# The last expert's second group in two halves of 256 rows, and its last four half steps tile by tile

### Which function is being tuned?

```
x = x + attention(layernorm(x), ctx)
xn = layernorm(x)
probs = softmax(xn @ gate_w)                       # (4, 1024, 8)
top_p, top_idx = top_k(probs per expert, 256)      # 256 tokens of each batch entry
h = gelu(xn[top_idx] @ w1[e])                      # 256 -> 1024
y = (h @ w2[e]) * top_p                            # 1024 -> 256
out = x;  out[top_idx] += y                        # for each of the 8 experts
```

### Which lines change?

Only the last expert changes. Its steps 8 to 15, which were group 1 with 512 rows each, become sixteen half steps 8 to 23 (`steps_of`, `part`): 8 to 15 are the eight chunks for rows 0 to 255 of group 1 (tiles 0 and 1), 16 to 23 are the eight chunks for rows 256 to 511 (tiles 2 and 3). In a half step `ff1` has six matmuls of 256 columns, `gelu` and the two instructions of `split_h` work on 128x256, and `ff2` has six matmuls. `y_rows` of group 1 is called twice, for tiles 0 and 1 after half step 15 and for tiles 2 and 3 after half step 23. Tile 3 adds up in `bank[2]` (`y_tile`), so that tiles 2 and 3 no longer share a bank. The last four half steps (20 to 23) are issued by `last_rows`: both remaining `ff1`, then the matmuls of tile 2 and of tile 3 in the order below, with a new semaphore `tile_done` after each of the two tiles. POOL's and SP's programs are the same.

```diff
+        def steps_of(last):
+            return ST + HC if last else ST
+
+        def part(s, last):
+            if last and s >= HC:
+                n = UT // 2
+                at = (s - HC) // HC * n
+                return 1, s % HC, slice(at, at + n), n
+            return s // HC, s % HC, slice(0, UT), UT
+
+        def y_tile(g, i, last):
+            if last and g == 1 and i == NL - 1:
+                return bank[2][:, 0:C]
+            return bank[4 + 2 * g + i // 2][:, (i % 2) * C:(i % 2 + 1) * C]
...
-                act.activation(hraw[s % 2][:], bank[s % 2][:], ACT.Gelu).then_inc(gelu_done, 1)
+                act.activation(hraw[s % 2][:, 0:width], bank[s % 2][:, 0:width], ACT.Gelu).then_inc(gelu_done, 1)
...
+                for i in range(lo, hi):
+                    if last and g == 1 and i >= NL // 2:
+                        act.wait_ge(tile_done, i - NL // 2 + 1)
+                    elif i % 2 == 0:
                         act.wait_ge(bank_done, (NL // 2) * (NU * e + g) + i // 2 + 1)
...
                     if s % HC == HC - 1:
-                        y_rows(s // HC, e)
+                        if last and s >= HC:
+                            half_of = (s - HC) // HC
+                            y_rows(1, e, last, half_of * NL // 2, (half_of + 1) * NL // 2)
+                        else:
+                            y_rows(s // HC, e, last, 0, NL)
...
-                        t = pe.matmul(bank[s % 2][:], w[:, j, k, :], xx[g][:, k, :], start=(m == 0), stop=(m == 5))
+                        t = pe.matmul(bank[s % 2][:, 0:width], w[:, j, k, :], xx[g][:, k, cols], start=(m == 0), stop=(m == 5))
...
+            TAIL = 4
+
+            def last_rows(e, steps):
+                a, b, c, z = range(steps - TAIL, steps)
+                ff1(c, ST * e + c, e, True)
+                ff1(z, ST * e + z, e, True)
+                for s in (a, b, c):
+                    pe.wait_ge(h_split, ST * e + s + 1)
+                    ff2_tile(s, NL - 2, True)
+                for s in (a, b):
+                    ff2_tile(s, NL - 1, True)
+                pe.wait_ge(h_split, ST * e + z + 1)
+                ff2_tile(z, NL - 2, True).then_inc(tile_done, 1)
+                for s in (c, z):
+                    t = ff2_tile(s, NL - 1, True)
+                t.then_inc(tile_done, 1)
...
-                dve.tensor_copy(hhi[s % 4][:], hraw[s % 2][:]).then_inc(h_hi, 1)
+                dve.tensor_copy(hhi[s % 4][:, 0:width], hraw[s % 2][:, 0:width]).then_inc(h_hi, 1)
```

More of the change, by code:

```diff
@@ L276, in build @@
         bank_done = sem("bank_done")
+        tile_done = sem("tile_done")
         y_ready = sem("y_ready")
@@ L568, in x_part, with gelu @@
                 act.activation(xhi[g][:, k], bank[src][:], ACT.Copy).then_inc(x_hi, 1)
-            def gelu(s, n):
+            def gelu(s, n, last):
+                width = part(s, last)[3]
                 act.wait_ge(ff1_done, n + 1)
@@ L573, in gelu, with y_rows @@
                     act.wait_ge(h_split, n - 1)
-                act.activation(hraw[s % 2][:], bank[s % 2][:], ACT.Gelu).then_inc(gelu_done, 1)
-            def y_rows(g, e):
-                act.wait_ge(pcol_ready, 2 * e + g + 1)
+                act.activation(hraw[s % 2][:, 0:width], bank[s % 2][:, 0:width], ACT.Gelu).then_inc(gelu_done, 1)
+            def y_rows(g, e, last, lo, hi):
+                if lo == 0:
+                    act.wait_ge(pcol_ready, 2 * e + g + 1)
                 if g == 0:
                     act.wait_ge(settled, e + 1)
-                for i in range(NL):
-                    if i % 2 == 0:
+                for i in range(lo, hi):
+                    if last and g == 1 and i >= NL // 2:
+                        act.wait_ge(tile_done, i - NL // 2 + 1)
+                    elif i % 2 == 0:
                         act.wait_ge(bank_done, (NL // 2) * (NU * e + g) + i // 2 + 1)
-                    act.activation(ysb[g][:, i, :], bank[4 + 2 * g + i // 2][:, (i % 2) * C:(i % 2 + 1) * C],
-                                       ACT.Copy, scale=pcol[g][:, i:i + 1]).then_inc(y_ready, 1)
+                    act.activation(ysb[g][:, i, :], y_tile(g, i, last), ACT.Copy,
+                                   scale=pcol[g][:, i:i + 1]).then_inc(y_ready, 1)
             for k in range(KC):
                 x_part(0, k, k + 1, 2 - k)
-            gelu(0, 0)
-            gelu(1, 1)
+            gelu(0, 0, False)
+            gelu(1, 1, False)
             def expert(e, last):
-                for s in range(ST):
+                for s in range(steps_of(last)):
                     if s in (1, 2):
@@ L611, in expert @@
                         w2_part(j, 0)
-                    if s + 2 < ST or not last:
-                        gelu(s + 2, ST * e + s + 2)
+                    if s + 2 < steps_of(last) or not last:
+                        gelu(s + 2, ST * e + s + 2, last)
                     if s % HC == HC - 1:
-                        y_rows(s // HC, e)
+                        if last and s >= HC:
[3 more added lines that the diff above has]
+                            y_rows(s // HC, e, last, 0, NL)
             run_experts(act, expert)
@@ L769, in turn_rows, with ff1 @@
                 t.then_inc(xg_turned, 1)
-            def ff1(s, n, e):
-                g, j = s // HC, s % HC
+            def ff1(s, n, e, last=False):
+                g, j, cols, width = part(s, last)
                 if j == 0:
@@ L783, in ff1, with ff2_tile, ff2 @@
                     for k in range(KC):
-                        t = pe.matmul(bank[s % 2][:], w[:, j, k, :], xx[g][:, k, :], start=(m == 0), stop=(m == 5))
+                        t = pe.matmul(bank[s % 2][:, 0:width], w[:, j, k, :], xx[g][:, k, cols], start=(m == 0), stop=(m == 5))
                         m += 1
                 t.then_inc(ff1_done, 1)
-            def ff2(s, n, e):
-                g, j = s // HC, s % HC
+            def ff2_tile(s, i, last):
+                g, j, cols, width = part(s, last)
+                at = i * P - cols.start
+                alone = last and g == 1 and i >= NL // 2
+                for m, (hh, w) in enumerate(((hhi, w2hi), (hhi, w2lo), (hlo, w2hi))):
+                    t = pe.matmul(y_tile(g, i, last), hh[s % 4][:, at:at + P], w[:, j, :],
+                                  start=(j == 0 and m == 0 and (alone or i % 2 == 0)), stop=(j == HC - 1 and m == 2),
+                                  skip_group_check=True)
+                return t
+            def ff2(s, n, e, last):
+                g, j, cols, width = part(s, last)
                 if g == 0:
@@ L793, in ff2 @@
                 pe.wait_ge(h_split, n + 1)
[L794 to L800, removed]
+                for i in range(cols.start // P, cols.stop // P):
+                    t = ff2_tile(s, i, last)
                     if j == HC - 1 and i % 2 == 1:
@@ L815, in _ @@
             ff1(1, 1, 0)
-            def expert(e, last):
-                for s in range(ST):
-                    if s + 2 < ST:
-                        ff1(s + 2, ST * e + s + 2, e)
+            TAIL = 4
[13 more added lines that the diff above has]
+                t.then_inc(tile_done, 1)
+            def expert(e, last):
+                steps = steps_of(last)
+                for s in range(steps):
+                    if last and s == steps - TAIL:
+                        last_rows(e, steps)
+                        break
+                    if s + 2 < steps:
+                        ff1(s + 2, ST * e + s + 2, e, last)
                     elif not last:
@@ L832, in expert @@
                         list_expert(e + 1)
-                    ff2(s, ST * e + s, e)
+                    ff2(s, ST * e + s, e, last)
             run_experts(pe, expert)
@@ L1114, in prob_column, with split_h @@
                 dve.tensor_copy(pcol[g][:].unsqueeze(2), xg[g][:, :, C:C + E][:, :, bass.ds(e, 1)]).then_inc(pcol_ready, 1)
[L1116 removed]
+            def split_h(s, n, last=False):
+                width = part(s, last)[3]
                 dve.wait_ge(gelu_done, n + 1)
[L1118 removed]
+                dve.tensor_copy(hhi[s % 4][:, 0:width], hraw[s % 2][:, 0:width]).then_inc(h_hi, 1)
                 dve.wait_ge(h_hi, n + 1)
[L1120 to L1121 removed]
+                dve.tensor_tensor(hlo[s % 4][:, 0:width], hraw[s % 2][:, 0:width],
+                                  hhi[s % 4][:, 0:width].bitcast(F32), ALU.subtract).then_inc(h_split, 1)
             def w1_rest(j, n):
@@ L1195, in expert @@
                         w2_rest(j, HC * (e + 1) + j)
-                    if s + 2 < ST or not last:
-                        split_h(s + 2, ST * e + s + 2)
+                    if s + 2 < steps_of(last) or not last:
+                        split_h(s + 2, ST * e + s + 2, last)
             run_experts(dve, expert)
```

### Where does the old version spend its time?

How to read it: one execution, slowest core, us unless ns; L and a number is a source line. 1 busy time by engine, 2 the same in 40 slices (tenths; PEclk the granted TensorE clock), 3 DMA queues, 4 the chain that set the end, 5 groups by cost and what they waited for, 6 DMA issues and landing times.

```text
span 521.7 us, 9685 instructions
## 1 busy us (share of the span) xinstructions
PE 467.1 (90%) x3208; PEld 415.5 (80%) x3208; DVE 304.7 (58%) x827; ACT 222.0 (43%) x549; POOL 202.9 (39%) x167
## 2 busy tenths in 40 slices
PE   4999936545999999999999999999999999999990
PEld 4787724435899989998988999899998988989890
DVE  3568658886745655655575466557555664654430
ACT  1368859500325524542544355245424533543320
POOL 4354330006028134640834282355408243822404
PEclk9989985555999999999999999999999999999995
DMA  7912325202505072424427151724434271412213
GB/s 225 338 53 94 110 80 215 118 1 75 172 16 88 22 201 46 78 84 117 71 52 193 29 82 24 198 52 72 111 90 73 50 201 31 82 22 31 24 18 40
DMA packets 34098, 47.98 MB, mean 92 GB/s; under 512 B 3745, under 2 KB 29474, under 8 KB 33570
## 3 DMA queue, kind: packets, MB, share of 16 engines
q0 software_dynamic: 12288, 17.08, 18.7%
q1 hardware_dynamic: 21794, 30.71, 17.8%
HBM read 30.72 MB, written 16.92 MB: 91 GB/s over the span
## 4 chain that ended last, share of the span: by engine, by line
PE 78%; DVE 8%; ACT 5%; issue 2%; DMA 2%; SPq 2%; POOL 1%; ACTq 0%; DVEq 0%; POOLq 0%
PE wide L798 35%; PE bank L784 34%; PE bank L623 4%; DMA x_all<-in_x_dram 2%; ACT ysb L519 2%; DVE over L962 2%; ACT prb L525 2%; DVE floor L975 1%; POOL out_dram L447 1%; PE wide L623 1%; PE bank L759 1%; DVE cand L957 1%; PE bank L700 1%; DVE reached L969 1%; PE wide L730 1%
## 5 line engine op out<-in xcount | busy, mean ns | idle before, releaser
L447 POOL DMA_INDIRECT out_dram<-ysb,sidx x64 | 105.0, 1641 | 112.4 <-ACT ysb L584 95.6
L798 PE MATMUL wide<-w2hi,hhi 128*128 128x256 f32 x512 | 147.8, 289 | 0.0
L798 PE MATMUL wide<-w2hi,hlo 128*128 128x256 f32 x512 | 144.9, 283 | 0.0
L798 PE MATMUL wide<-w2lo,hhi 128*128 128x256 f32 x512 | 144.5, 282 | 0.0
L574 ACT ACTIVATE hraw<-bank 128x512 f32<-128x512 f32 x128 | 76.3, 596 | 136.3 <-PE bank L784 136.3
L439 POOL DMA_INDIRECT xg<-xn_rows,gidx x64 | 65.1, 1017 | 158.6 <-issue 89.4
L1118 DVE CAST hhi<-hraw 128x512 fp32r<-128x512 f32 x128 | 55.0, 430 | 96.9 <-ACT hraw L574 96.9
L798 PEld LDWEIGHTS wide<-w2hi,hhi 128*128 128x128 f32 x512 | 96.9, 189 | 4.0
L798 PEld LDWEIGHTS wide<-w2lo,hhi 128*128 128x128 f32 x512 | 96.6, 189 | 3.7
L798 PEld LDWEIGHTS wide<-w2hi,hlo 128*128 128x128 f32 x512 | 96.5, 189 | 0.0
L1120 DVE TENSOR_TENSOR hlo<-hraw,hhi 128x512 fp32r<-128x512 f32 x128 | 88.8, 694 | 4.4
(11 more groups left out here) (149 smaller groups left out, 496.8 us busy)
## 6 DMA issues: line engine op xcount, KB each, us to landing
w1raw<-in_L_ffn_w_dram SPq DMA_DIRECT2D x8, 1024.0 KB, 5.9
w2raw<-in_L_ffn_w_dram SPq DMA_DIRECT2D x8, 1024.0 KB, 10.0
xn_rows<-x_all SPq DMA_DIRECT2D x4, 1060.0 KB, 4.0
out_dram<-x_all SPq DMA_DIRECT2D x8, 512.0 KB, 2.9
x_all<-in_x_dram SPq DMA_DIRECT2D x3, 1024.0 KB, 10.6
x_all<-in_x_dram SPq DMA_DIRECT2D x2, 512.0 KB, 6.0
xg<-xn_rows,gidx POOLq DMA_INDIRECT x64, 2.8
out_dram<-ysb,sidx POOLq DMA_INDIRECT x64, 4.0
```

The costliest lines, as they stand in the source:

```text
L447: pool.indirect_dma_start(out=out_rows, out_offset=at, in_=ysb[g][:, i, :], in_offset=None, compute_op=ALU.add).then_inc(rows_added, 16)
L798: t = pe.matmul(o, hh[s % 4][:, i * P:(i + 1) * P], w[:, j, :], start=(j == 0 and m == 0 and i % 2 == 0), stop=(j == HC - 1 and m == 2), s ...
```

### What were the times without the change?

| what | value |
|---|---|
| median of three runs | 521.34 us (520.19 to 521.48) |
| the profiled execution, its own time | 523.48 us |
| span of the profiled execution, from its first to its last instruction | 521.7 us |
| mean granted clock of TensorE over the span | 0.934 |
| PE's last matmul in the span | starts at 508.22 us |
| the last scatter's start on POOL | 514.73 us |

### What did the forecast say?

PE was taken to set the overall pace, with POOL's serial scatters of four tiles bounding the last 6 us. The terms -3.72 + 0.40 + 0.12 = -3.20 us took 521.34 to 518.1 us, range 516.9 to 519.8.

### Faster or slower?

Faster: a run takes 0.58% less time than it did.

| | before | changed |
|---|---|---|
| median of 8 runs | 521.48 us | 518.51 us |
| ratio of the runs | | 0.9942, 95% interval 0.9929 to 0.9956 |
| span of the profiled execution | 521.7 us | 514.6 us |
| from step 8's first matmul to the last scatter | 31.87 us | 28.32 us |

The change makes the kernel 3.0 us faster (2.3 to 3.7 by the interval). It was predicted at 3.2 us, 518.1, in a range of 516.9 to 519.8.

A forecast was written before the change was run, and what follows sets the result against it.

The forecast's parts named there:

- two scatters leave the tail: At the end on POOL: two of four scatters run under PE's remaining work, 2 x 1.86 us, -3.72 us.
- cost 1: PE, eight steps' `ff1`: two halves take 1.44 us against 1.39 whole, +0.40 us; bounds 0 and +3.0.
- cost 2: ACT and DVE between `ff1` and `ff2`: half step 22's tile 2 waits +0.12 us; bounds 0 to +0.71.
- What bounds the kernel: PE sets the whole's pace; the last 6 us are POOL's serial work on four tiles ready at once.
- What the early half removes: Group 1's tiles 0 and 1: scatters run from about 500.2 to 503.7 under PE's work, removing 3.72 us.
- Where the tail begins: From PE's end through ACT to POOL: distances stay, ACT to POOL 1.27 us, so the tail moves with PE's end.
- Rival 1: PE: each of 16 added `ff1`/`ff2` changes exposes a weight load, 520.7 us; chance 0.11, wholly or by half.
- Rival 2: PE in the last expert runs out of fetched code, 2.9 us per wait, 523.9 us with two; chance 0.05.
- Rival 3: ACT reaches tiles 0 and 1 only with tiles 2 and 3; only costs remain, 521.9 us; chance 0.02.

The follow-up runs named there:

- two scatters fewer: The kernel before, without the scatters of tiles 2 and 3 of the last group, their rows left out of the output; median 517.72 us, ratio 0.9913.
- a quarter of the bytes: The kernel before, its last four scatters each moving 64 instead of 256 columns, into a scratch tensor; one execution, 522.62 us.
- tile 2 first: The changed kernel with tile 2 of all four half steps, then tile 3 of all four, behind the last `ff1`; one execution, 518.93 us.
- 384 and 128 rows: The changed kernel with the last group as 384 and 128 rows instead of two times 256, in the loop's own order; median 520.28 us, ratio 0.9966.

### Why was the prediction right, point by point?

| term | predicted | in the trace |
|---|---|---|
| two scatters leave the tail | -3.72 us | -3.78: PE's last matmul to the last scatter, 6.51 before, 2.73 after |
| cost 1, more matmuls | +0.40 us | +0.13: PE's last matmul lies 25.59 us behind step 8 instead of 25.36, less the wait |
| cost 2, the chain | +0.12 us | +0.10: the one gap behind 502.63 |
| sum, to the last scatter | -3.20 us | -3.55 |
| from there to the end of the span | 0 | +0.14; in the seven other executions with whole rows it is 6.95 to 7.21 us |

**What bounds the kernel.** Right. The experiments with two scatters fewer and with a quarter of the bytes show it from two sides: 3.72 us go with two of POOL's turns, none of POOL's time goes with the bytes.

**What the early half removes.** Right in place and size. The first early scatter starts 496.35 - 479.17 = 17.18 us behind step 8; the prediction had 500.2 - 482.86 = 17.3. POOL was free for 4.68 us by then.

**Where the tail begins.** Right: from tile 2's last matmul to ACT it is 504.36 - 504.04 = 0.32 us (0.38 before, for tile 1), from ACT to POOL 1.28 (1.27), from scatter to scatter 1.85 (1.86). The prediction named a landing later than 3.8 us as a sign against it. The view of the scatter's line in the changed kernel, for the last expert's eight, has one of 4.0 us:

```profile
DMA to landing us min/median/max: 3.6/3.8/4.0
```

It belongs to the scatter of group 0 that takes 1.80 us (below); the two of the tail land after 3.7 and 3.8. The prediction also said that the tail follows PE's end; here the two are tied by the six matmuls between them. The experiment with tile 2 first shows which of the two counts: the first tile.

**Cost 1 was mis-sized**, +0.13 for +0.40. The step that was off is the price of 0.120 us for a matmul of 256 columns, taken from the 36 in a row of before. Where `ff1` and `ff2` alternate, six take 0.71 us, 0.118 each: two halves of `ff1` are 0.03 us dearer than a whole one, and `ff2`'s two halves are 0.02 us cheaper (1.42 us for 1.44). Eight times the difference is 0.1 us, which the trace shows within its rounding. Its upper bound, +3.0, was far off: no change between `ff1` and `ff2` shows a gap.

**Cost 2** was right with its middle value. From the end of half step 22's turn (the 0.71 us before the last `ff1`) to the first unhindered place of its tile 2 the chain takes 1.53 us; 1.56 had been worked out. Most casts take 0.29 to 0.30 us (mean 0.32), against 0.30.

**The rivals.** Rival 1 didn't happen: no change between `ff1` and `ff2` shows a gap. At 128 columns the matmuls of `ff1` themselves are dear, which is another thing. The sustained spacing that the Trainium skill gives in "TensorE: Matmul & The Clock Gate", section "Back-to-back issue gap", would have put 98 ns (an estimate, on a straight line between its 81 ns for 128 columns and its 131 ns for 512) on 256 columns. The traces don't agree at any of the sizes: 118 ns for 256, 232 for 512 and 103 for 128, and the measurement decides. Rival 2: in the row of that stretch PE is busy for all of the 25.80 us from 479.10 on, at a granted clock of 1.00, and the only gap between matmuls is the 0.10 us that DVE ends, so no code was waited for:

```profile
479.10:504.90 25.80, 25.80 (x218) 25.68 (x217) 12.57 (x33) 8.84 (x23) 9.64 (x6) 1.00 0.27 31
```

Rival 3 is excluded by the scatter at 496.35.

**The absolute time.** 518.1 us was predicted and 518.51 measured. The traces show 3.4 us gained and the medians 3.0, both within the interval of 2.3 to 3.7. That the medians come out as near as 0.4 us is in part luck, since the executions of the changed kernel alone lie between 516.38 and 519.92; the traces are the sharper measure, since the executions differ ahead of the change.

### What carries over to other kernels?

Where a tail is a row of equal turns on one engine, its length is the turns that are left when the first piece is ready; so make pieces ready earlier, one by one, even at the price of a short wait on the engine that computes. Halving the work to get there costs little as long as the smaller matmul costs about half: here one of 256 columns does (0.118 us against 0.232), one of 128 doesn't (0.103). And when a change is smaller than the spread of the executions, measure from the first instruction that differs, in the trace.

### What was not expected of the hardware?

**The spread of the executions lies at the front.** From SP's first load of `w1` from memory inside the loop over experts to step 8 of the last expert all ten traces show the same time within 0.05 us (before 482.86 - 136.07 = 346.79 us; the changed kernel 479.17 - 132.40 = 346.77; the latest start, that of 384 and 128 rows, 484.00 - 137.21 = 346.79). Up to that load they differ by 4.8 us. In the four executions with the latest start the granted clock was below full between 20 and 40 us, as these rows of the stretches show (before, then changed):

```profile
20.00:40.00 20.00, 18.87 (x116) 15.45 (x115) 13.82 (x63) 11.92 (x43) 8.61 (x6) 0.91 0.38 131
...
20.00:40.00 20.00, 19.13 (x122) 15.26 (x121) 16.04 (x78) 13.87 (x51) 9.15 (x7) 1.00 0.44 153
```

With a mean of 0.91 or 0.83 there, step 8 started at 482.48 to 484.00 us in four executions; with 1.00 at 479.17 to 482.14 in six. Why the clock was at its lower level in some executions for a part of that stretch was not tried, and the rest of the spread is open as well.

**POOL and DVE at the same time.** In the changed kernel the third scatter of group 0 takes 1.80 us instead of 1.55, and in the second run of it again, at the same place; some casts that fall into a scatter take up to 0.54 us instead of 0.29, others no longer than usual. Here nothing waits for either, and the cause was not tried.
